# Last stage of a fused block on one core: order of the quarter products, place of the last scale, and split of the low parts

## What was changed

The scale of the second batch norm is multiplied into the second weights once, at the start of the stage; the shift and the residual are added in one VectorE instruction that reads the product from PSUM, and ScalarE's evacuation to `fo` goes. Of the four low parts three are made on VectorE and one on GpSimd. The quarter products of `b_rest` move from the end of the unit to right behind those of `a_rest`, and now open the accumulation that `b_terms` completes; the waits move with them.

```diff
--- before.py
+++ after.py
@@ -86,7 +86,7 @@
 })
 PACK3 = Pack({
     "wa": (128, 3 * HID), "wb": (PP, HID), "wfa": (HA, C), "wfb": (2 * HB, C),
-    "s1a": (HA, 1), "t1a": (HA, 1), "s1b": (2 * HB, 1), "t1b": (2 * HB, 1), "s2": (PP, 1), "t2": (PP, 1),
+    "s1a": (HA, 1), "t1a": (HA, 1), "s1b": (2 * HB, 1), "t1b": (2 * HB, 1), "s2_row": (128, C), "t2": (PP, 1),
     "be_a": (128, 1), "be_b": (PP, 1),
 })
 
@@ -1283,7 +1283,6 @@
         pre_b = sb("pre_b", [2 * HB, 2, HT])
         hid_a = [sb(f"hid_a{k}", [HA, 2, 2, HT]) for k in range(3)]
         hid_b = [sb(f"hid_b{k}", [2 * HB, 2, HT]) for k in range(2)]
-        fo = [sb(f"fo{k}", [PP, 2, HT]) for k in range(2)]
         ps_a = ctx.enter_context(nc.psum_tensor("ps_a", [128, 4, 512], F32))
         ps_b = ctx.enter_context(nc.psum_tensor("ps_b", [128, 2, 512], F32))
         ps_f = ctx.enter_context(nc.psum_tensor("ps_f", [128, 2, 512], F32))
@@ -1300,7 +1299,7 @@
             sem("a_mid"), sem("a_main"), sem("a_mm"), sem("b_main"), sem("b_mm"), sem("f_mm"))
         two_a_set, two_b_set = sem("two_a_set"), sem("two_b_set")
         mid_a_set, pre_a_set, mid_b_set, pre_b_set = sem("mid_a_set"), sem("pre_a_set"), sem("mid_b_set"), sem("pre_b_set")
-        gelu_a_done, gelu_b_done, f_set, result = sem("gelu_a_done"), sem("gelu_b_done"), sem("f_set"), sem("result")
+        gelu_a_done, gelu_b_done, f_folded, result = sem("gelu_a_done"), sem("gelu_b_done"), sem("f_folded"), sem("result")
         LAST_PIECES = ((0, 4), (4, 6), (6, C1))
 
         def w(name):
@@ -1312,7 +1311,7 @@
         MID, EDGE_TERMS = (1, 2), (0, 3)
         MADE = (1, 3, 2, 0)
         HI_ORDER = (1, 3, 2, 0)
-        LO_POOL, LO_DVE = (3, 0), (1, 2)
+        LO_POOL, LO_DVE = (0,), (1, 2, 3)
 
         def term_weights(term, columns):
             if term in EDGE_TERMS:
@@ -1410,14 +1409,15 @@
             def a_middle(t):
 
                 pe.wait_ge(v_hi_set, 4 * t + 4)
-                pe.wait_ge(v_lo_dve, 2 * t + 2)
+                pe.wait_ge(v_lo_dve, 3 * t + 2)
                 if t >= 1:
                     pe.wait_ge(mid_a_set, t)
                 a_products(t, MID).then_inc(a_mid, 1)
 
             def a_edges(t):
 
-                pe.wait_ge(v_lo_pool, 2 * t + 2)
+                pe.wait_ge(v_lo_dve, 3 * t + 3)
+                pe.wait_ge(v_lo_pool, t + 1)
                 if t >= 1:
                     pe.wait_ge(pre_a_set, t)
                 a_products(t, EDGE_TERMS).then_inc(a_main, 1)
@@ -1448,30 +1448,30 @@
 
             def b_terms(t):
 
-                if t >= 1:
-                    pe.wait_ge(pre_b_set, t)
                 for side, terms in enumerate((EDGE_TERMS, MID)):
                     for to, term in enumerate(terms):
                         for a in range(2):
                             at = 1 - a if term == 3 else a
                             mm = pe.matmul(ps_b[HB * at:HB * at + HB, to, part(side)], term_weights(term, slice(HA, HID)),
-                                           v[t % 2][:, term, a, :], start=side == 0, stop=side == 1, skip_group_check=True)
+                                           v[t % 2][:, term, a, :], start=False, stop=True, skip_group_check=True)
                 mm.then_inc(b_main, 1)
 
             def b_rest(t):
 
+                if t >= 1:
+                    pe.wait_ge(pre_b_set, t)
                 for odd in range(2):
                     for a in range(2):
                         at = 1 - a if odd else a
                         mm = pe.matmul(ps_b[HB * at:HB * at + HB, odd, part(0)], w("wb")[BO * a:BO * a + C, HA:HID],
-                                       pixels(t, a, odd), start=False, stop=True, skip_group_check=True)
+                                       pixels(t, a, odd), start=True, stop=False, skip_group_check=True)
                 mm.then_inc(b_mm, 1)
 
             def f_from_b(t):
 
                 pe.wait_ge(gelu_b_done, t + 1)
                 if t >= 1:
-                    pe.wait_ge(f_set, t)
+                    pe.wait_ge(result, t)
                 for odd in range(2):
                     for a in range(2):
                         at = 1 - a if odd else a
@@ -1501,6 +1501,7 @@
             pe.wait_ge(wmid_set, 2)
             pe.wait_ge(w_lo_set, 4)
             pe.wait_ge(f_rows_set, 1)
+            pe.wait_ge(f_folded, 2)
             for t in range(UNITS + 2):
                 if t < UNITS:
                     a_middle(t)
@@ -1510,11 +1511,11 @@
                     f_from_b(t - 2)
                 if t < UNITS:
                     a_rest(t, True)
+                    b_rest(t)
                 if t >= 2:
                     f_from_a(t - 2)
                 if t < UNITS:
                     b_terms(t)
-                    b_rest(t)
 
         @block.scalar
         def _(act):
@@ -1533,7 +1534,7 @@
                 act.activation(two_a[:, :], ps_a[:, bank(2), 0:2 * HT], ACT.Copy).then_inc(two_a_set, 1)
 
             def second_b(t):
-                act.wait_ge(b_mm, t + 1)
+                act.wait_ge(b_main, t + 1)
                 if t >= 1:
                     act.wait_ge(mid_b_set, t)
                 act.activation(two_b[:, :], ps_b[:, 1, part(1)], ACT.Copy).then_inc(two_b_set, 1)
@@ -1551,16 +1552,10 @@
                     act.wait_ge(f_mm, t - 1)
                 act.activation(hid_b[t % 2][:, :, :], pre_b[:, :, :], ACT.Gelu, bias=shift_b[:, :], scale=w("s1b")).then_inc(gelu_b_done, 1)
 
-            def f_out(t):
-                act.wait_ge(f_mm, t + 1)
-                if t >= 2:
-                    act.wait_ge(result, t - 1)
-                act.activation(fo[t % 2][:, :, :], ps_f[0:PP, :, 0:HT], ACT.Identity, bias=w("t2"), scale=w("s2")).then_inc(f_set, 1)
-
             act.wait_ge(shifts_set, 2)
             for term in HI_ORDER:
                 high_part(0, term)
-            for t in range(UNITS + 2):
+            for t in range(UNITS + 1):
                 if 1 <= t <= UNITS:
                     second_b(t - 1)
                 if t + 1 < UNITS:
@@ -1574,8 +1569,6 @@
                     gelu_b(t - 1)
                 if t + 1 < UNITS:
                     high_part(t + 1, HI_ORDER[3])
-                if t >= 2:
-                    f_out(t - 2)
                 if t < UNITS:
                     gelu_a(t)
 
@@ -1597,6 +1590,8 @@
             for k in range(2):
                 dve.tensor_scalar(wmid[k][:, :], wmid[k][:, :], 0.5, None, op0=ALU.mult).then_inc(wmid_set, 1)
             dve.memset(ps_f[BO // 2:BO, :, :], 0.0).then_inc(f_rows_set, 1)
+            for name in ("wfa", "wfb"):
+                dve.tensor_tensor(w(name), w(name), w("s2_row"), ALU.mult).then_inc(f_folded, 1)
             dve.memset(xr[1][BO // 2:BO, :], 0.0).then_inc(xr_zeroed, 1)
 
             def mix_b(t):
@@ -1641,9 +1636,10 @@
                 b = pair % 2
                 if c == 0:
                     dve.wait_ge(x2_in[b], (pair // 2 + 1) * X_DMAS * 16)
-                dve.wait_ge(f_set, t + 1)
+                dve.wait_ge(f_mm, t + 1)
                 px = xr[b][:, c * T1:(c + 1) * T1].rearrange("q (x e) -> q e x", e=2)
-                dve.tensor_tensor(px, px, fo[t % 2][:, :, :], ALU.add).then_inc(result, 1)
+                dve.scalar_tensor_tensor(out=px, in0=ps_f[0:PP, :, 0:HT], scalar=w("t2"), in1=px, op0=ALU.add,
+                                         op1=ALU.add).then_inc(result, 1)
 
             dve.wait_ge(wmid_set, 2)
             for term in range(4):
@@ -1666,6 +1662,7 @@
                     join_a(t)
                 if t + 1 < UNITS:
                     low_part(t + 1, LO_DVE[1])
+                    low_part(t + 1, LO_DVE[2])
                 if t >= 2:
                     add_result(t - 2)
 
@@ -1796,7 +1793,7 @@
     return PACK3.filled({
         "wa": wa, "wb": wb, "wfa": wf2[0:HA], "wfb": np.concatenate([wf2[HA:], wf2[HA:]]),
         "s1a": bn1_scale[0:HA], "t1a": bn1_shift[0:HA], "s1b": np.tile(bn1_scale[HA:], 2), "t1b": np.tile(bn1_shift[HA:], 2),
-        "s2": both(bn2_scale), "t2": both(bn2_shift),
+        "s2_row": np.tile(bn2_scale, (128, 1)), "t2": both(bn2_shift),
         "be_a": np.concatenate([ln2_b, ln2_b, ln2_b[0:rest]]), "be_b": both(np.tile(ln2_b[rest:], 3)),
     })
 
```

## The program it belongs to

```python
y = _layer_norm(x, ln2_g, ln2_b)
y = jax.lax.conv_general_dilated(y, w_ffn1, (1, 1), 'SAME', dimension_numbers=dn)   # 3x3, 48 -> 192
y = y * bn1_scale + bn1_shift
y = jax.nn.gelu(y, approximate=False)
y = jax.lax.conv_general_dilated(y, w_ffn2, (1, 1), 'SAME', dimension_numbers=dn)   # 1x1, 192 -> 48
y = y * bn2_scale + bn2_shift
return x + y
```

## Where the time went without the edit

| what | before |
|---|---|
| time, median of 3 runs | 2730.7 us (2730.19 to 2732.32) |
| the profiled execution: time, span | 2733.26 us, 2731.4 us |
| PE (TensorE) busy | 2600.5 us, 95% |
| DVE (VectorE) busy | 2299.0 us, 84% |
| ACT (ScalarE) busy | 2090.6 us, 77% |
| POOL (GpSimd) busy | 2023.6 us, 74% |
| last stage, 2150 to 2300 us: PE, DVE, ACT, POOL busy | 149.97, 148.71, 116.27, 146.12 of 150 us |
| granted TensorE clock there | 1.00 of full speed |

### Profiler output for the unedited kernel

One profiled execution on the slowest core, in us unless ns is written; L12 is line 12 of the kernel. 1 busy time (PEld: TensorE's weight loads), 2 busy tenths in 40 slices (PEclk: granted clock), 3 DMA queues, 4 the chain that ended last, 5 costly groups with the idle time before them and its releaser, 6 DMA issues. The chain is left out here.

```text
span 2731.4 us, 97909 instructions
## 1 busy us (share of the span) xinstructions
PE 2600.5 (95%) x35944; PEld 1605.3 (59%) x35944; DVE 2299.0 (84%) x3649; ACT 2090.6 (77%) x3862; POOL 2023.6 (74%) x2135
## 2 busy tenths in 40 slices
PE   6888699999999999999999999999799999999999
PEld 2333256666666666666666666665566666666665
DVE  1222289999999999999999999997699999999998
ACT  2444278888888888888888888887577777777776
POOL 0222367777777777777777777776799999999997
PEclk9989699999999999999999999999799999999999
DMA  6552312121221211212212122126698887987971
GB/s 161 143 143 72 81 44 51 47 53 48 50 52 46 53 49 49 53 47 51 51 47 53 49 49 52 48 52 124 103 152 145 137 153 127 153 148 134 155 123 37
DMA packets 235858, 231.14 MB, mean 85 GB/s; under 512 B 117872, under 2 KB 230608, under 8 KB 232720
## 3 DMA queue, kind: packets, MB, share of 16 engines
q1 hardware_dynamic: 235696, 228.95, 41.5%
HBM read 151.07 MB, written 77.76 MB: 84 GB/s over the span
## 5 line engine op out<-in xcount | busy, mean ns | idle before, releaser
L657 POOL TENSOR_TENSOR kex<-ks,cw 112x294 f32<-112x294 f32 x1024 | 778.3, 787 | 18.3 <-ACT ks L956 18.3
L651 POOL TENSOR_TENSOR s<-s,mx 113x588 f32<-113x588 f32 x256 | 300.3, 1173 | 356.0 <-DVE mx L1109 356.0
L1385 POOL TENSOR_TENSOR v<-ya 128x448 f32<-128x448 f32 x448 | 472.7, 1084 | 23.0 <-PE ps_b L1457 22.5
L1102 DVE TENSOR_TENSOR s<-ps_s,bias 113x588 f32<-113x588 f32 x512 | 391.9, 765 | 81.9 <-PE ps_s L742 81.9
L754 PEld LDWEIGHTS ps_t<-cw,s 113*98 113x98 f32 x3072 | 288.5, 128 | 267.9 <-issue 227.5
L754 PE MATMUL ps_t<-cw,s 113*98 113x113 f32 x3072 | 398.6, 266 | 25.8 <-ACT pt L987 25.0
L1109 DVE TENSOR_REDUCE mx<-s 113x12 f32<-113x588 f32 x512 | 389.0, 760 | 8.9
L771 PEld LDWEIGHTS ps_o<-vs,pt 98*49 98x49 f32 x12288 | 302.5, 126 | 138.6 <-DVE on L1133 74.9
L742 PE MATMUL ps_s<-kex,q 48*49 48x294 f32 x4096 | 367.6, 424 | 1.5 <-issue 1.4
L980 ACT ACTIVATE s<-s 113x588 f32<-113x588 f32 x512 | 355.4, 694 | 1.9 <-POOL s L651 1.7
L987 ACT ACTIVATE pt<-ps_t 98x588 f32<-98x588 f32 x512 | 336.5, 657 | 19.4 <-PE ps_t L754 7.3
(11 more groups left out here) (171 smaller groups left out, 6099.6 us busy)
## 6 DMA issues: line engine op xcount, KB each, us to landing
ya<-y_chunks SPq DMA_DIRECT2D x64, 532.9 KB, 7.4
y_chunks<-y SPq DMA_DIRECT2D x256, 76.1 KB, 1.8
xin<-x_chunks SPq DMA_DIRECT2D x256, 73.5 KB, 2.5
xres<-x_chunks SPq DMA_DIRECT2D x256, 73.5 KB, 1.9
x_chunks<-xo SPq DMA_DIRECT2D x256, 73.5 KB, 1.8
out<-xr SPq DMA_DIRECT2D x30, 588.0 KB, 7.1
yb<-y_chunks SPq DMA_DIRECT2D x96, 177.6 KB, 11.2
xr<-x_chunks SPq DMA_DIRECT2D x32, 514.5 KB, 7.9
```

Source lines behind the costliest of these rows:

```text
L651: pool.tensor_tensor(by_head(s_sb[d]), by_head(s_sb[d]), mx[d][:, :, :].rearrange("q i h -> q (i h)").unsqueeze(2).to_broadcast([QP, 2 * H ...
L657: ins = pool.tensor_tensor(kex[a][:, win, :, :], ks[:, win, :].unsqueeze(1).to_broadcast([PP, HEADS, N]), w("head").unsqueeze(2).to_broadc ...
L1102: dve.tensor_tensor(s_sb[d][:, :, :], ps_s[0:QP, :, 0:HN], bias[:, low, int(d == DUOS - 1), :].unsqueeze(1).to_broadcast([QP, 2, HN]), ALU ...
L1385: pool.tensor_tensor(v[t % 2][:, term, :, :].rearrange("q a (r x) -> q a r x", r=R1), first, second, op).then_inc(v_set, 1)
```

## On the chip

New time over old: 0.991, so faster.

The changed kernel takes 2707.66 us (2701.13 to 2709.73, 4 runs) beside 2731.51 us for the kernel before on the same chip: 23.9 us less, ratio 0.991 with a 95% interval of 0.9897 to 0.9922. The profiled execution took 2701.13 us, its span is 2699.3 us.

A forecast was written before the change was run, and what follows sets the result against it. The prediction took VectorE to bound the last stage before, with TensorE close behind, and TensorE likeliest after: about 6.75 us per unit, 0.27 us less, times 112 units, 30 us, so 2700 us, range 2678 to 2722.

The forecast's parts named there:

- VectorE sets the period before and TensorE follows closely: Last stage before the change: VectorE sets about 7.02 us per unit; TensorE's weight load starts 0.07 us after its low part.
- TensorE sets the period after, near 6.75 us: Last stage after the change: TensorE likeliest sets about 6.75 us per unit, 0.27 us less, times 112 units: 30 us.
- 0.2 to 0.3 us gained on TensorE: Moving the quarter products from the unit's end behind the others saves TensorE 0.2 to 0.3 us, giving 6.7 to 6.8.
- no second switch: Quarter products in their new place avoid a second switch; 0.33 us of stopped weight loading stood before them in the old.
- The 0.40 us: Estimated TensorE time of the eight quarter-size instructions once placed behind the other quarter products: 0.40 us.
- The 0.62 us: TensorE time read for the eight quarter-size instructions standing alone at the end of a unit, 2306.78 to 2307.40: 0.62 us.
- VectorE's sum becomes 6.4 to 6.8 us: VectorE per unit: 7.02 - 0.75 + 0.53 = 6.80 us, less up to 0.4 if the first low part becomes undisturbed.
- The addition from PSUM: VectorE's residual addition reading PSUM, sized at 0.63 us, replaces one with two SBUF operands at 1.38 us: 0.75 us gained.
- The way to a slower kernel, low parts held by GpSimd: GpSimd holds two VectorE low parts at 1.36 us net each: 7.63 us per unit, 2799 us; slower given 0.06.
- The split of low parts: One more low part on VectorE costs 0.53 us undisturbed, about 1.4 us beside GpSimd's own; GpSimd loses one of two.

## Review

### Why the prediction was right, and which term was mis-sized

The last stage works through 112 units, and its time, from its own first instruction to the end, fell from 810.6 to 787.4 us. The main cause: before the change two limits of nearly the same height lay over each other, VectorE (with the time that it and GpSimd hold one another up) at 7.02 us per unit and TensorE at 6.99 us. The fold of the scale, which cut the residual addition from 1376 to 673 ns, took the first out of the way, and only then could the reordered quarter products shorten TensorE's unit to 6.81 us. The runs show both halves: the reordering alone left the time where it was (2730.43 us against 2730.62 us, ratio 0.9999), the fold with the split but without the reordering gave 7 us (2723.64 us against the same 2730.62), and all together gave 24 us (2707.66 us against 2731.51 us, ratio 0.991).

- **The forecast that VectorE sets the period before and TensorE follows closely.** Right as to TensorE: its first weight load of a unit started 0.07 us after a VectorE low part ended, and it did so still when TensorE's own work had been shortened. What the profile before couldn't say is how closely TensorE followed: 0.03 us per unit, seen once VectorE was freed and TensorE kept its old order. That it is VectorE's work alone is not shown: with the reordering alone, at the same 7.02 us, GpSimd was busy 300.00 of 300 us and VectorE 291.99. The fold also shortened GpSimd's terms, from 1091 to 947 ns, and which of the two freed the unit wasn't tried apart.
- **The forecast that TensorE sets the period after, near 6.75 us.** The engine was right: with the residual addition cut further, from 673 to 264 ns, the last stage stayed at 787.8 us beside 787.4, and with two of TensorE's twelve large products left out it fell to 758.1 us. The size was off by 0.06 us per unit, some 7 us in all: 6.81 us instead of 6.75.
- **The mis-sized term: 0.2 to 0.3 us gained on TensorE, of which the sum took 0.27.** The rows behind it give less: 0.62 us for the eight quarter products `b_rest` in their old place, less 0.40 us behind `a_rest`, is 0.22 us. The 0.40 us was forecast well; it measured 0.42 + 0.52 - 0.53 = 0.41 us (from the last `a_rest` to `b_rest`, on to `f_from_a`, less what `a_rest` to `f_from_a` takes without them). The 0.62 us held TensorE's wait for the low part: with VectorE out of the way the same stretch takes 0.57 us. That did no harm, because the 7.02 us from which it was taken held the same wait. So 0.57 - 0.41 = 0.16 us comes from the order of the products, as the stage times say too ((805.0 - 787.4) / 112 = 0.16 us), and (810.6 - 805.0) / 112 = 0.05 us from the wait that went (0.03 us by single units): 0.21 us together. For anything beyond its 0.22 us the forecast gave only the words "no second switch", from one shape of weights to another. Of the two stops of the weight load around `b_rest` one did go: in their new place the quarter products follow `a_rest` without a stop, where 0.33 us stood ahead of them. The other stayed, ahead of a unit's first product: 0.33 us in the new order, 0.36 us in the old one. Such stops, 0.30 to 0.36 us, stand in the changed kernel where the shape of the weights goes from 128x128 to 48x64, from 48x64 to 128x48 and from 128x64 to 128x128, and none from 128x48 to 128x64. "TensorEngine Tiling (Array Packing)" of the Trainium skill, section Key Properties, says that a change of tiling mode drains the array. The stops agree with it; which changes of shape are changes of mode no run here tests.
- **The forecast that VectorE's sum becomes 6.4 to 6.8 us.** Too high, without harm. The addition from PSUM was sized at 0.63 us and took 0.67 us. The whole of VectorE's work, with its low parts undisturbed, is about 6.2 us: in the kernel with the old order of products VectorE stood idle for 0.78 of 6.99 us. In the changed kernel the records fill 6.81 us, because low parts that meet GpSimd are held.
- **The way to a slower kernel, low parts held by GpSimd.** The forecast named it as the strongest rival, at 2799 us. The holding came: the lone low part took 0.91 us instead of 0.61, and the pair 1.65 us instead of 1.15, 0.8 us in a unit. It cost nothing: the first low part of the pair, for which TensorE's next unit waits, still ended 0.47 us before TensorE got there, and with a low part given back to GpSimd, where VectorE stood idle 0.86 us in a unit, the last stage took the same time (787.5 us). "SBUF — State Buffer" of the Trainium skill, section Who interferes with whom, says that a VectorE instruction with two inputs in SBUF contends with a GpSimd instruction that reads SBUF, and that the contention is an exclusive lock. The trace agrees: a held low part ended 0.48 us after GpSimd's instruction did, and the addition with one input in PSUM stayed at 0.67 us beside GpSimd's terms.
- **The split of low parts, which the forecast priced at 0.53 us for VectorE without asking what it buys.** It is worth nothing here: with the low parts divided two to two the kernel took 2706.47 us, ratio 0.9924 (0.9907 to 0.994) to the kernel before, and its last stage 787.5 us beside 787.4. GpSimd has less than 0.2 us of a unit to spare in that form, so the split gives GpSimd room without moving the time.
- **The profiled spans** differ by 32.1 us, 9 us more than the change gave in its stage. The stages ahead, untouched, had ended 9 us earlier in the one execution. Whoever divides 32.1 us by 112 units gets 0.29 us and takes the forecast of 0.27 us for nearly exact; the change gave 0.21 us.

### What to carry to other kernels

When two engines look full, free each alone and see: here one part of the change gave nothing by itself, the other 7 us, and both 24 us. A stretch of instructions that ends with a wait holds more than the price of those instructions (0.62 us here, 0.57 without the wait); take the price from a place where nothing waits behind it. Compare a stage from its own first instruction, not by the whole span, when other stages vary by as much as the gain.

### What was not expected of the hardware

VectorE's busy share didn't tell whether it was the limit. It was 148.71 us of 150 before, when TensorE waited for its low parts, and 148.65 us of 150 after, when 0.41 us of its work per unit could be taken away without any effect. Records of instructions with both inputs in SBUF hold the wait for GpSimd: the same low part measured 0.61 us undisturbed, 882 ns on the mean in the changed kernel and 1.44 us at its longest place before. "Perfetto Trace Analysis" of the Trainium skill, section Identifying the Most-Contended Engine, takes the occupancy of VectorE as a fair measure of how close it is to its roofline, and the engine with the highest occupancy for the one to optimise first. Here the measurement differs, and it decides: after the change VectorE's records fill 148.65 us of 150, and less work on it gave nothing.

The holding goes both ways. GpSimd's four terms took 1091 ns each on the mean before and 947 ns after VectorE's addition with two SBUF inputs was gone. Its low part took 1142 ns in the changed kernel, where GpSimd makes one per unit, and 1548 ns each with the low parts two to two, where VectorE's own low parts fall beside them.
